# A macaron layer's first phase: x loads and y1 stores in pieces of 128 tokens, and bo's row loaded later

**Trace summary.** How to read it: one execution, slowest core, us unless ns; L and a number is a source line. 1 busy time by engine, 2 the same in 40 slices (tenths; PEclk the granted TensorE clock), 3 DMA queues, 4 the chain that set the end, 5 groups by cost and what they waited for, 6 DMA issues and landing times.

```text
span 1467.6 us, 22587 instructions; the slowest of 8 cores (1441.0 to 1467.6 us)
## 1 busy us (share of the span) xinstructions
PE 1403.2 (96%) x6488; PEld 629.4 (43%) x6488; DVE 1167.8 (80%) x2040; ACT 824.3 (56%) x1153; POOL 359.5 (24%) x410
## 2 busy tenths in 40 slices
PE   6997599999999999999999799999999999999997
PEld 2443244444444444444444344444444444444443
DVE  3685488988888888888755688888888888888888
ACT  2352344544445444545465667676777676767773
POOL 0121022222221221222100233223333332223233
PEclk9999799999999999999999899999999999999999
DMA  9999966999877666663370425445534544554425
GB/s 263 248 223 134 153 192 151 203 217 198 182 193 201 190 166 170 164 194 101 101 244 31 143 59 164 151 165 173 157 124 129 151 158 151 165 172 163 124 88 151
DMA packets 228217, 238.75 MB, mean 163 GB/s; under 512 B 194816, under 2 KB 194816, under 8 KB 220032
## 3 DMA queue, kind: packets, MB, share of 16 engines
q1 hardware_dynamic: 32576, 181.46, 34.8%
q10 hardware_dynamic: 191136, 47.47, 23.0%
q0 software_dynamic: 4384, 8.39, 4.1%
HBM read 114.34 MB, written 83.89 MB: 135 GB/s over the span
## 4 chain that ended last, share of the span: by engine, by line
PE 81%; DMA 6%; DVE 3%; ACT 2%; issue 2%; DVEq 1%; ACTq 1%; SPq 1%; POOL 1%; POOLq 0%
PE pp L414 39%; PE pp L607 14%; PE pp L438 14%; PE pp L584 13%; DMA u2f<-u 2%; DMA uf<-u 1%; DMA xr<-A 1%; DMA xr<-Wt 1%; DVEq L1019 1%; PE pp L394 1%; ACTq L761 1%; DVE er L1073 0%; DVE er L1152 0%; ACT rr L821 0%; SPq L202 0%
## 5 line engine op out<-in xcount | busy, mean ns | idle before, releaser
L414 PE MATMUL pp<-u2f,W 128*128 128x512 bf16 x3008 | 667.5, 379 | 1.0 <-ACT rr L821 0.7
L414 PEld LDWEIGHTS pp<-u2f,W 128*128 128x128 bf16 x3008 | 294.2, 98 | 356.3 <-issue 1.9
L438 PE MATMUL pp<-Mb,uf 128*128 128x512 bf16 x1024 | 235.3, 383 | 27.8 <-DMA uf<-u 27.7
L607 PE MATMUL pp<-Mb,uf 128*128 128x512 bf16 x1024 | 231.2, 382 | 11.7 <-DMA uf<-u 9.8
L584 PE MATMUL pp<-W 128*128 128x512 bf16 x960 | 209.8, 379 | 0.8 <-DVE W L1167 0.8
L438 PEld LDWEIGHTS pp<-Mb,uf 128*128 128x128 bf16 x1024 | 100.5, 99 | 150.8 <-issue 35.1
L607 PEld LDWEIGHTS pp<-Mb,uf 128*128 128x128 bf16 x1024 | 98.4, 98 | 140.9 <-issue 29.2
L748 ACT ACTIVATE nb<-rs 128x1 f32<-128x1 f32 x60 | 17.7, 295 | 235.9 <-issue 109.8
L295 POOL TENSOR_TENSOR rs<-rs,c_mhalf 128x1 f32<-128x1 f32 x64 | 67.9, 1060 | 326.6 <-DVE rs L1034 326.6
L351 POOL TENSOR_SCALAR rs<-mv 128x1 f32<-128x1 f32 x64 | 30.6, 477 | 468.1 <-DVE mv L1020 466.2
L584 PEld LDWEIGHTS pp<-W 128*128 128x128 bf16 x960 | 93.8, 98 | 114.4 <-issue 1.4
(11 more groups left out here) (71 smaller groups left out, 1539.0 us busy)
## 6 DMA issues: line engine op xcount, KB each, us to landing
xr<-x SPq DMA_DIRECT2D x16, 2048.0 KB, 10.6
y1sp<-xr SPq DMA_DIRECT2D x16, 2048.0 KB, 7.7
xr<-y1sp SPq DMA_DIRECT2D x16, 2048.0 KB, 7.9
out<-xr SPq DMA_DIRECT2D x63, 512.0 KB, 2.6
u2sp<-u2f SPq DMA_DIRECT2D x16, 1024.0 KB, 5.1
u2f<-u2sp SPq DMA_DIRECT2D x15, 1024.0 KB, 10.9
xr<-A SPq DMA_DIRECT2D x16, 512.0 KB, 15.2
xr<-Wt SPq DMA_DIRECT2D x8, 256.0 KB, 11.2
```

The source lines that it names most:

```text
L414: ins = t.matmul(out=bank, lhsT=w[:, D * d + 128 * c: D * d + 128 * c + 128], rhs=fm[:, TILE * d: TILE * d + TILE], start=(d == 0), stop=( ...
L438: ins = t.matmul(out=F1PAIR(b)[:, 512 * h: 512 * h + 512], lhsT=UF[b % 4][:, 128 * c: 128 * c + 128], rhs=Mb[:, D * c + 512 * h: D * c + 5 ...
L607: ins = t.matmul(out=fpair(k, q)[:, 512 * h: 512 * h + 512], lhsT=UF[b % 4][:, 128 * c: 128 * c + 128], rhs=Mb[:, D * c + 512 * h: D * c + ...
```

**Old kernel.**

| | us |
|---|---|
| median of 3 runs | 1462.06 |
| lowest run | 1461.66 |
| span of the profiled execution, core 3 (the slowest) | 1467.6 |
| spans of the other cores in it | 1441.0 (core 2) to 1457.5 (core 6) |
| TensorE matmul busy in core 3 | 1403.2 (96%) |
| VectorE / ScalarE / GpSimd busy in core 3 | 1167.8 / 824.3 / 359.5 |
| DMA, share of 16 engines: queue of SyncE / of the transposes / of GpSimd | 34.8% / 23.0% / 4.1% |

**Computes.**

```python
h(x, ...)  = tanh(layernorm(x) @ W @ A1 @ A2 + bias)          # the "ffn"
x  = x + 0.5 * h(x)                                            # y1
n  = layernorm(x)
Q, K, V = fmap(n@Wq+bq), fmap(n@Wk+bk), n@Wv+bv                # fmap = elu + 1
KV, Ksum   = sum over tokens of K*V, of K                      # per sequence, per column
x  = x + gelu((Q * KV / (Q*Ksum + 1e-6)) @ Wo + bo)
x  = x + 0.5 * h(x)
```

**Modification.** The semaphores of x and of the y1 stores are split by block. Loads and stores each take one block (512 KB) where they took four; the store of a block goes out when its y1 is written, and the load of the block that takes its place, 12 blocks on, goes out behind the next block's store. The order on SyncE's queue is rewritten to suit: u2 stores go out behind the y1 store of block 4k + 5, bo's row behind that of block 20. A y1 store now writes 4 KB in each partition's row of y1sp; it wrote 16 KB.

```diff
-        def load_x(k):
-            s.dma_start(out=XR[k % 3].rearrange("p (sb d) -> p sb d", d=D),
-                        in_=x_d[k * TILE:(k + 1) * TILE, :].rearrange("(sb p) d -> p sb d", p=128),
-                        ).then_inc(s_x[k % 3], 16)
+        def load_x(b):
+            k, q = b // 4, b % 4
+            s.dma_start(out=XR[k % 3][:, D * q: D * q + D], in_=x_d[128 * b: 128 * b + 128, :],
+                        ).then_inc(s_x[k % 3][q], 16)
+
+        def store_y1(b):
+            k, q = b // 4, b % 4
+            s.wait_ge(v_y1, b + 1)
+            s.dma_start(out=y1sp[k][:, D * q: D * q + D], in_=XR[k % 3][:, D * q: D * q + D],
+                        ).then_inc(s_y1st[k % 3][q], 16)
+
+        def store_u2(k):
+            if k == 0:
+                s.wait_ge(a_t2, 4)
+            else:
+                for q in range(4):
+                    s.wait_ge(s_u2t[q], 16 * k)
+            s.dma_start(out=u2sp[k], in_=U2F[k % 2]).then_inc(s_u2st[k % 2], 16)
...
-        load_x(2)
-        s.dma_start(out=BO, in_=brow_d["bo"].partition_broadcast(128)).then_inc(s_bo, 16)
-        for k in range(NT):
-            s.wait_ge(v_y1, 4 * (k + 1))
-            s.dma_start(out=y1sp[k], in_=XR[k % 3]).then_inc(s_y1st[k % 3], 16)
-            if k == NT - 1:
-                s.wait_ge(s_u2st[0], 16)
-                for i in range(2):
-                    s.dma_start(out=Q0F[i], in_=u2sp[0][:, 2 * D * i: 2 * D * i + 2 * D]).then_inc(s_q0f, 16)
-            if k == 0:
-                s.wait_ge(a_t2, 4)
-            else:
-                for q in range(4):
-                    s.wait_ge(s_u2t[q], 16 * k)
-            s.dma_start(out=u2sp[k], in_=U2F[k % 2]).then_inc(s_u2st[k % 2], 16)
-            if k + 3 < NT:
-                s.wait_ge(s_y1st[k % 3], 16 * (k // 3 + 1))
-                if k == 0:
-                    s.wait_ge(g_n2, 4)
-                else:
-                    s.wait_ge(a_n2, 4 * k)
-                load_x(k + 3)
+        for b in range(8, 12):
+            load_x(b)
+        for b in range(NB):
+            store_y1(b)
+            if b >= 1 and b + 11 < NB:
+                f = b - 1
+                s.wait_ge(s_y1st[(f // 4) % 3][f % 4], 16 * (f // 12 + 1))
+                if f < 4:
+                    s.wait_ge(g_n2, f + 1)
+                else:
+                    s.wait_ge(a_n2, f - 3)
+                load_x(f + 12)
+            if b % 4 == 1 and b >= 5:
+                store_u2((b - 5) // 4)
+            if b == 20:
+                s.dma_start(out=BO, in_=brow_d["bo"].partition_broadcast(128)).then_inc(s_bo, 16)
+        s.wait_ge(s_u2st[0], 16)
+        for i in range(2):
+            s.dma_start(out=Q0F[i], in_=u2sp[0][:, 2 * D * i: 2 * D * i + 2 * D]).then_inc(s_q0f, 16)
+        store_u2(NT - 1)
...
         def stats1(b):
-            if b % 4 == 0:
-                v.wait_ge(s_x[(b // 4) % 3], 16 * (b // 12 + 1))
+            v.wait_ge(s_x[(b // 4) % 3][b % 4], 16 * (b // 12 + 1))
```

More of the change, by code:

```diff
@@ L91, in build_program @@
     s_wk, s_wv, s_wq, s_wo = sem("s_wk"), sem("s_wv"), sem("s_wq"), sem("s_wo")
-    s_x = [sem(f"s_x{i}") for i in range(3)]
-    s_y1st = [sem(f"s_y1st{i}") for i in range(3)]
+    s_x = [[sem(f"s_x{i}_{q}") for q in range(4)] for i in range(3)]
+    s_y1st = [[sem(f"s_y1st{i}_{q}") for q in range(4)] for i in range(3)]
     s_u2st = [sem(f"s_u2st{i}") for i in range(2)]
@@ L205, in sync_program @@
                 s.wait_ge(v_cast, 8)
-                load_x(0)
+                for b in range(4):
+                    load_x(b)
         s.dma_start(out=ibf, in_=ibf_d).then_inc(s_ibf, 16)
@@ L211, in sync_program @@
         s.wait_ge(v_cast, 2 * NCH + 8)
-        load_x(1)
+        for b in range(4, 8):
+            load_x(b)
         s.dma_start(out=BF, in_=brow_d["bfn"].partition_broadcast(128)).then_inc(s_bf, 16)
         s.wait_ge(s_wv, 16)
-        load_x(2)
-        s.dma_start(out=BO, in_=brow_d["bo"].partition_broadcast(128)).then_inc(s_bo, 16)
-        for k in range(NT):
-            s.wait_ge(v_y1, 4 * (k + 1))
-            s.dma_start(out=y1sp[k], in_=XR[k % 3]).then_inc(s_y1st[k % 3], 16)
-            if k == NT - 1:
-                s.wait_ge(s_u2st[0], 16)
-                for i in range(2):
-                    s.dma_start(out=Q0F[i], in_=u2sp[0][:, 2 * D * i: 2 * D * i + 2 * D]).then_inc(s_q0f, 16)
-            if k == 0:
-                s.wait_ge(a_t2, 4)
-            else:
-                for q in range(4):
-                    s.wait_ge(s_u2t[q], 16 * k)
-            s.dma_start(out=u2sp[k], in_=U2F[k % 2]).then_inc(s_u2st[k % 2], 16)
-            if k + 3 < NT:
-                s.wait_ge(s_y1st[k % 3], 16 * (k // 3 + 1))
-                if k == 0:
-                    s.wait_ge(g_n2, 4)
-                else:
-                    s.wait_ge(a_n2, 4 * k)
-                load_x(k + 3)
+        for b in range(8, 12):
+            load_x(b)
+        for b in range(NB):
[5 more added lines that the diff above has]
+                    s.wait_ge(g_n2, f + 1)
+                else:
+                    s.wait_ge(a_n2, f - 3)
[8 more added lines that the diff above has]
+        store_u2(NT - 1)
         def load_y1(k):
@@ L244, in sync_program @@
         for i in range(3):
-            s.wait_ge(s_y1st[i], 16 * ((NT + 2 - i) // 3))
+            for q in range(4):
+                s.wait_ge(s_y1st[i][q], 16 * ((NT + 2 - i) // 3))
         for i in range(2):
```

**Predicted.** TensorE was taken to bound the kernel. Some 14 us off core 3 (shorter wait, 2 us or so of clock loss) leaves core 6 setting the end: 1462 - 10 = 1452, 1453 us with the rest; range 1443 to 1467.

**Outcome.** Change in run time: +1.3%.

The changed kernel is slower than the kernel before by 1.26%: the ratio is 1.0126, with a 95% interval of 1.0075 to 1.0176. It took 1470.87 and 1489.69 us in the two executions that count, beside 1458.59 to 1462.06 us in five of the kernel before. The forecast was 1453 us, 1443 to 1467.

The account below looks back on a forecast made before the run.

Parts of the forecast that it names:

- TensorE bounds the kernel, and finer loads and stores in the steady part take nothing off the end.: Steady part of the first phase: TensorE has no gap in core 3, so finer loads and stores there gain nothing.
- The transposes meet shorter backlogs in the ramp; the wait falls to about half.: 106 to 190 us: with bursts split into 512 KB pieces, core 3's wait falls from 27.7 to about 15 us.
- the first load and store that it named: 2 MB load at 112.29 us, up to 15 us earlier; 2 MB store at 128.55, three pieces at 108-113 us.
- Some 14 us off the slowest core, then the next one sets the end, 1453 us.: Kernel's end: core 3 gains some 14 us; core 6, 10 us below it before, then sets 1453 us.
- The way to the other side that was named: 110 to 160 us: 2 MB of x pulled in lengthen the backlog at some 120 GB/s by 17 us, for 1479 us.
- within 2%: Whole kernel: time changes by at most 2% either way, chance 0.91; faster by over 2% 0.04, slower 0.05.

**Why the prediction was wrong.**

**The measured cause, outright.** The changed kernel is 1.26% slower because its loads of x and stores of y1 now run nearly all the time, beside the DMA transposes. Where the chunks of Wq and Wo come in as a third stream (230 to 420 us), the transposes of one to three cores land late (in 23.5 us instead of 5.2 in the worst), and TensorE waits for them. In the profiled execution that cost TensorE 30.3 us in the slowest core, where the kernel before lost at most 3.2 us. Five runs stand behind it:

- With the weights' loads left out, the same spread traffic cost 0.2 us in the mean there (0.9 in the worst core), and the kernel took 1.0016 times as long as the kernel before.
- With the weights moved 22 blocks later the stall went along: up to 33.9 us at 420 to 620 us, and at most 1.0 us at 230 to 420 us.
- With the pieces kept but both loads and stores sent in bursts of four at the old moments, the ratio was 1.0049.
- With only the stores of y1 back in bursts the ratio was 0.9995, and with only the loads of x back in bursts it was 1.0151. This points to the spreading of the stores. It does not prove it alone to be the cause: with only the stores in bursts the loads also went out three blocks later, and a stall was still there, 17.2 us in the worst core.

**"TensorE bounds the kernel, and finer loads and stores in the steady part take nothing off the end."** The first half held. The second is the step that failed: it was argued from TensorE running full there that nothing could be won, and from there, silently, that nothing could be lost. No term for a loss in the steady part stood in the sum, and it measured 30.3 us in the slowest core, 6.4 us in the mean of the cores. The DMA engines were 0.9 busy there before the change, with transposes that landed in 5 to 7 us.

**"The transposes meet shorter backlogs in the ramp; the wait falls to about half."** In the profiled execution this came out: idle TensorE from 110 to 230 us went from 10.8 to 5.6 us in the mean of the cores and from 28.0 to 12.6 us in the worst, against a forecast of 27.7 to about 15. The backlogs were not shorter for all transposes. From 110 to 190 us those of u1, for which TensorE had waited, landed sooner in five of eight cores (medians of 3.2 to 11.5 us by core, 3.4 to 16.3 before), but those of u2 landed later in six of eight (3.2 to 13.5 us, 3.4 to 5.1 before). And the gain in the worst core is not firm. Three more profiles with stores and loads block by block had a ramp of 10.2 / 29.4 us (bo's row put back), 8.8 / 22.2 us (weights later) and 5.5 / 21.8 us (no weights), so a core that loses 20 us or more there is still met. The moments were off too: the pieces of the first load and store that it named left at 109.7 to 125.3 us and 117.3 to 140.0 us in the slowest core. They had been put at up to 15 us ahead of 112 us, and at 108 to 113 us for three pieces of the store.

**"Some 14 us off the slowest core, then the next one sets the end, 1453 us."** Wrong, as the slowest core is no fixed core: core 3 set the end before, cores 6 and 5 after, and others in variants. The time is the maximum over eight cores, and the change made the tail longer, not the mean: over all executions the mean core took 1448.1 us (1448.6 before), but 5 of 32 cores took over 1465 us, where before it was 1 of 260. That finer pieces can save something on the mean core shows only where the steady part does not lose it again: without the weights, and with the stores in bursts, the mean core took 1444.5 and 1444.9 us.

**The way to the other side that was named** (the 2 MB of x pulled into the ramp lengthen the backlog there, 1479 us) hit the size by luck, for executions of 1470.9 and 1489.7 us: the loss came from 300 us on and not in the ramp, and the ramp cost no more than before. By its own size, 1.2% above 1462 us, it fell into "within 2%" (0.91), and outside a range that ended at 1467.

**Bo's row** had been taken out of the crowded ramp. Put back alone it leaves the ratio at 1.0126 (1.0058 to 1.0194), so it is not the cause.

The Trainium skill, "DMA: Bandwidth & Descriptors", section "Queues, rings and completion order", says that each DMA engine takes turns between the queues that have work for it, a packet at a time. By that rule a transpose's small packets wait their turn whenever another queue has work. The trace agrees in direction, as from 300 to 400 us transposes landed in a median of 3.0 to 4.8 us by core without the weights' queue, and in 4.6 to 7.3 us with it in the five cores that did not stall. Turns alone do not make a packet of the transposes' queue hold an engine for 87 ns in the stalled core beside 32 ns in another under the same program. Its section "Bandwidth" advises transfers of at least 1 MiB. A single transfer agrees: a 2 MB load landed in 10.6 us in the median of the first phase before (198 GB/s) and a piece of 512 KB in 6.9 after (76 GB/s). The time of this kernel does not hang on it, as the same pieces with the stores in bursts took 0.9995 of the time before.

What stays open: why one core falls behind and its neighbour does not, and whether it is the bytes of the weights or their way over GpSimd's queue that matters, as both went together in every run. And why spreading the stores alone, with the loads in bursts, had the highest ratio (1.0151, all cores 1459 to 1478 us): the trace shows idle time once in a tile, behind the moment when loads and stores go out together, but no run takes that meeting apart further.

**What to carry to other kernels.**

A stretch in which the bounding engine never waits is a place to lose as well as one with nothing to win: before moving DMA traffic, look at the share of the DMA engines there and at how long the latency-critical transfers take to land, and price what they would do with company all the time. Bursts with pauses served small critical transfers, here the DMA transposes, better than an even stream; when transfers are cut up, keep loads and stores from meeting, above all where a third queue is active. And where the time is that of the slowest of eight cores, compare the mean and the spread of all cores' spans over many executions, and all cores' idle per stretch, not one core with itself.

**What the runs showed of the hardware.**

- Cores under one program can differ in how fast their DMA engines work, by degrees and for a time. From 300 to 400 us in the changed kernel a packet of the transposes' queue held an engine for 29 to 35 ns in five cores, 49 and 52 ns in two, and 87 ns in one. With the weights later, three cores moved 160 GB/s from 420 to 620 us at a DMA share of 1.06 to 1.12, and the five others 194 to 203 GB/s at 0.97 to 1.02. The worst core of the changed kernel went from 150 GB/s (300 to 420 us) to 184 (420 to 500 us) once the weights were in; others came back while they were still loading. Part of the lower rate may follow from the stall itself, as a core whose TensorE waits asks for less; no run separates the two.
- A DMA transpose on ScalarE's queue can hold that queue while it is issued: 1.23 us at the least, 8.91 us at most in the slowest core before, 11.04 us in the stalled core (15.29 us with bo's row put back), and ScalarE's activations wait behind it. The transposes' latency thus reaches TensorE along two ways.
